# Small weights and head biases laid out on the host with the contraction first, in a two-layer transformer kernel

**Trace summary.** How to read it: one execution, slowest core, us unless ns; L and a number is a source line. 1 busy time by engine, 2 the same in 40 slices (tenths; PEclk the granted TensorE clock), 3 DMA queues, 4 the chain that set the end, 5 groups by cost and what they waited for, 6 DMA issues and landing times.

```text
span 427.7 us, 8922 instructions
## 1 busy us (share of the span) xinstructions
PE 422.6 (99%) x3096; PEld 380.7 (89%) x3096; DVE 311.3 (73%) x913; ACT 248.8 (58%) x676; POOL 169.2 (40%) x293
## 2 busy tenths in 40 slices
PE   8999999999999999999999999999999999999997
PEld 8888889999999999999999999999997777567897
DVE  5967576787787988887877776748589995588442
ACT  4666651886868788787868687433414622463120
POOL 3232001655455455545455530101167106799100
PEclk9999999999999999999999999999999999999999
DMA  6740011501010101010000000000099952999002
GB/s 206 182 130 2 0 51 49 196 3 51 2 51 0 51 3 49 2 33 20 2 2 2 2 2 2 25 14 14 14 295 298 306 153 75 246 306 280 7 14 86
DMA packets 42026, 34.45 MB, mean 81 GB/s; under 512 B 6736, under 2 KB 40192, under 8 KB 41984
## 3 DMA queue, kind: packets, MB, share of 16 engines
q1 hardware_dynamic: 41600, 32.85, 27.1%
q0 software_dynamic: 384, 1.05, 0.9%
HBM read 31.80 MB, written 2.10 MB: 79 GB/s over the span
## 4 chain that ended last, share of the span: by engine, by line
PE 98%; ACT 1%; issue 0%; DVE 0%; POOL 0%; POOLq 0%; DVEq 0%
PE bank L965 22%; PE bank L966 22%; PE bank L967 22%; PE bank L1163 5%; PE bank L1175 3%; PE bank L1154 3%; PE bank L1396 2%; PE bank L1363 2%; PE bank L1407 2%; PE bank L1383 2%; PE bank L1408 2%; PE bank L1205 2%; PE bank L1053 1%; PE bank L1312 1%; PE bank L1015 1%; PE bank L1351 1%
## 5 line engine op out<-in xcount | busy, mean ns | idle before, releaser
L601 POOL TENSOR_TENSOR arena<-arena,rinv 128x384 f32<-128x384 f32 x64 | 52.9, 827 | 81.2 <-DVE rinv L1680 81.2
L965 PE MATMUL bank<-XTl,WA 128*128 128x512 f32 (+1 forms) x126 | 51.9, 412 | 0.0
L967 PE MATMUL bank<-XTh,WA 128*128 128x512 f32 (+1 forms) x126 | 49.1, 390 | 0.0
L966 PE MATMUL bank<-XTh,WA 128*128 128x512 f32 (+1 forms) x126 | 49.1, 389 | 0.0
L791 ACT ACTIVATE PT<-bank 128x256 fp32r<-128x256 f32 x64 | 24.4, 381 | 34.2 <-PE bank L1163 34.1
L1684 DVE TENSOR_TENSOR PT<-bank,PT 128x256 fp32r<-128x256 f32 x64 | 27.2, 425 | 18.8 <-ACT arena L792 18.7
L965 PE MATMUL bank<-WA,XTh 128*128 128x256 f32 x128 | 38.3, 299 | 0.0
L966 PE MATMUL bank<-WA,XTl 128*128 128x256 f32 x128 | 35.7, 279 | 0.0
L967 PE MATMUL bank<-WA,XTh 128*128 128x256 f32 x128 | 35.7, 279 | 0.0
L592 POOL CAST Q<-arena 128x128 fp32r<-128x128 f32 x64 | 18.6, 290 | 37.6 <-PE bank L967 37.6
L1672 DVE CUSTOM_DVE_ANT_0 arena<-bank,posm 128x128 f32<-128x128 f32 x64 | 18.1, 283 | 20.9 <-PE bank L967 20.8
(11 more groups left out here) (345 smaller groups left out, 1471.2 us busy)
## 6 DMA issues: line engine op xcount, KB each, us to landing
arena<-in_L_ffn_Wg SPq DMA_DIRECT2D x6, 704.0 KB, 7.9
arena<-in_L_ffn_Wu SPq DMA_DIRECT2D x6, 704.0 KB, 10.1
arena<-in_L_ffn_Wd SPq DMA_DIRECT2D x6, 512.0 KB, 7.4
arena<-in_L_attn_Wk SPq DMA_DIRECT2D x8, 256.0 KB, 2.6
arena<-in_L_attn_Wv SPq DMA_DIRECT2D x8, 256.0 KB, 3.5
arena<-in_L_attn_Wo SPq DMA_DIRECT2D x1, 2048.0 KB, 9.2
arena<-in_L_ffn_Wd SPq DMA_DIRECT2D x6, 192.0 KB, 7.4
arena<-in_L_attn_Wq SPq DMA_DIRECT2D x4, 256.0 KB, 4.5
```

The lines of the kernel that those rows point to most:

```text
L601: pool.tensor_tensor(pr, pr, r[:, :, None].to_broadcast([P, 3, P]), ALU.mult).then_inc(s_p, 1)
L965: pe.matmul(dst, wh, xl, start=start, stop=False)
L966: pe.matmul(dst, wl, xh, start=False, stop=False)
L967: return pe.matmul(dst, wh, xh, start=False, stop=stop)
```

**Timings so far.**

| | us |
|---|---|
| time, median of 3 | 430.81 |
| the profiled execution's own time | 429.98 |
| its span | 427.7 |
| PE busy | 422.6 (99%), 3096 matmuls |
| PE weight loads busy | 380.7 (89%) |
| DVE busy | 311.3 (73%) |
| ACT busy | 248.8 (58%) |
| POOL busy | 169.2 (40%) |
| PE idle with a named releaser | 1.6 (ident), 0.7 (XTh), 0.2 (PT) |

**Computes.**

```python
xn = layernorm(x)
q, k, v = xn @ Wq + bq, xn @ Wk + bk, xn @ Wv + bv          # 256 -> 2048: 16 heads of 128
attn0 = causal_softmax(q k^T / sqrt(128)) v @ Wo + bo
h = silu(xn @ rw1.T + rb1)                                  # router, 64 hidden
logits = (h @ rw2.T + rb2)[:, :16] + gates                  # top 2 of 16
ffn0 = xn @ W.T + bias + einsum(einsum(xn, A) * coeff, B)   # 16 experts of rank 16
x = x + attn0 + ffn0
xn = layernorm(x)
qkv = xn @ weight_qkv.T                                     # 256 -> 384, 16 heads of 16, 4 kv heads
attn1 = causal_softmax(...) @ weight_proj.T
ffn1 = experts(xn, Wr, Wg, Wu, Wd) + shared(xn, Wsg, Wsu, Wsd) * sigmoid(xn @ Wse)   # top 4 of 32
out = x + attn1 + ffn1
```

**Patch.** The host hands over transposed copies of W, rw1, rw2, A, B and weight_proj, the three head biases as one 128 x 48 array, and weight_qkv, Wr and Wse as one 256 x 417 array. The loads are contiguous rows of these. All turns of weights and biases on TensorE go. B2, projT, R2T and VC are loaded straight in place; the others are split by ScalarE and VectorE from the staged copy in SBUF.

```diff
+            sp.dma_start(VC[:], a["head_biases"]).then_inc(s_vb, 16)
...
+            sp.dma_start(stR, rows_first(a["L0_ffn_rw1"])).then_inc(s_r, 16)
             sp.wait_ge(s_pad, 3)
+            sp.dma_start(R2T[0:HID, :], a["L0_ffn_rw2"]).then_inc(s_r, 16)
...
-            sp.dma_start(stA, a["L0_ffn_A"].rearrange("(o e) r i -> (e r) o i", o=2)).then_inc(s_sw, 16)
-            for o in range(2):
-                sp.dma_start(stB[:, o], a["L0_ffn_B"][:, P * o:P * o + P, :].rearrange("e p r -> p e r")).then_inc(s_sw, 16)
-            sp.dma_start(stQKV, two(a["L1_attn_weight_qkv"])).then_inc(s_sw, 16)
+            sp.dma_start(stW, rows_first(a["L0_ffn_W"])).then_inc(s_sw, 16)
+            sp.dma_start(stA, rows_first(a["L0_ffn_A"])).then_inc(s_sw, 16)
+            sp.dma_start(B2, rows_first(a["L0_ffn_B"])).then_inc(s_sw, 16)
+            sp.dma_start(stQ, rows_first(a["second_layer_in"])).then_inc(s_sw, 16)
+            sp.dma_start(projT[:], rows_first(a["L1_attn_weight_proj"])).then_inc(s_sw, 16)
...
@@ ScalarE
-            act.wait_ge(s_t, 2)
             act.wait_ge(s_pad, 3)
-            nc.scalar.activation(R1T[:, :, 0:HID], pb[5][:, 0:2 * HID]..., ACT.Copy).then_inc(s_tc, 1)
-            nc.scalar.activation(R2T[0:HID, :], pb[5][0:HID, 256:256 + E0], ACT.Copy).then_inc(s_tc, 1)
+            act.wait_ge(s_r, 80)
+            nc.scalar.activation(R1T[:, :, 0:HID], stR, ACT.Copy).then_inc(s_tc, 1)
...
-                    for i, dst in enumerate((WTh[:], ATh[:], B2)):
-                        weight_copy(3 + i, dst.rearrange("p c n -> p (c n)"), pb[5 + i][:])
+                    weight_copy(WTh[:], stW, 5)
+                    weight_copy(ATh[:], stA, 5)
...
-                    weight_copy(6, QWh[:, 0, 0:QKV], pb[5][:, 0:QKV])
-                    weight_copy(7, QWh[:, 1, 0:QKV], pb[6][:, 0:QKV])
-                    act.wait_ge(s_bo, 96)
-                    nc.scalar.activation(QWh[:, :, QKV:QN - 1], QR[:], ACT.Copy).then_inc(s_tc, 1)
-                    weight_copy(8, projT[:].rearrange("p c n -> p (c n)"), pb[7][:])
+                    weight_copy(QWh[:, :, 0:QN - 1], stQ, 5)
@@ TensorE
-            pe.wait_ge(s_vb, 48)
-            pe.transpose(pb[6][:, 0:48], VB, ident[0:48, 0:48]).then_inc(s_t, 1)
             second_queries()
...
             queries(7)
-            router_turn()
             for n in range(8, 12):
                 queries(n)
             router_hidden()
             for n in range(12, 16):
                 queries(n)
             router_logits()
-            pe.wait_ge(s_sw, 96)
-            square(5, stW)
-            square(6, stA)
-            square(7, stBf)
-            for n in range(16, 24):
-                queries(n)
-            pe.wait_ge(s_tc, 5)
-            pe.wait_ge(s_tl, 3)
-            for c in range(C):
-                for o in range(3):
-                    ins = pe.transpose(pb[5 + c][:, P * o:P * o + P], stQKV[:, o, P * c:P * c + P], ident[:])
-                ins.then_inc(s_t, 1)
-            square(7, stP)
-            for n in range(24, 32):
+            for n in range(16, 32):
                 queries(n)
@@ VectorE
-            dve.wait_ge(s_t, 1)
-            nc.vector.tensor_copy(VC[:], pb[6][:, 0:48]).then_inc(s_vc, 1)
-            dve.wait_ge(s_vc, 1)
+            dve.wait_ge(s_vb, 16)
             nc.vector.tensor_scalar(bqs[:], VC[:, 0:H], SCALE, None, ALU.mult).then_inc(s_vc, 1)
...
-                    for c in range(C):
-                        weight_low(6 + c, QWl[:, c, 0:QKV], pb[5 + c][:, 0:QKV], QWh[:, c, 0:QKV])
-                    weight_low(8, QWl[:, :, QKV:QN - 1], QR[:], QWh[:, :, QKV:QN - 1])
+                    weight_low(4, QWl[:, :, 0:QN - 1], stQ, QWh[:, :, 0:QN - 1])
```

More of the change, by code:

```diff
@@ L118, in program @@
         VP = region(27648, 1024).rearrange("p (b n) -> p b n", b=B)
[L119 to L127, removed]
+        stW = Vf[:, 0:512].rearrange("p (c n) -> p c n", c=C)
+        stA = Vf[:, 512:1024].rearrange("p (c n) -> p c n", c=C)
+        stQ = Vf[:, 1024:1024 + C * (QN - 1)].rearrange("p (c n) -> p c n", c=C)
+        stR = Vf[:, 2816:2816 + C * HID].rearrange("p (c n) -> p c n", c=C)
         bo2 = Vf[:, 3264:3776].rearrange("p (o i) -> p o i", o=2)
@@ L140, in program @@
         QWl = nc.alloc_sbuf_tensor_at("QWl", [P, C, QN], FR, offset=at_xt + 4096)
-        QR = sb("QR", [P, C, E1 + 1])
         projT = sb("projT", [P, C, D])
@@ L273, in program @@
         s_xtl = sem("xt_low_ready")
-        s_t = sem("weights_transposed")
         s_tc = sem("transposed_weights_copied")
@@ L396, in program @@
         wv_t = a["L0_attn_Wv"].rearrange("(c p) n -> p c n", p=P)
-        two = lambda w: w.rearrange("(o p) i -> p o i", p=P)
-        row = lambda v, k: v.rearrange("(h d) -> h d", h=k)
+        rows_first = lambda w: w.rearrange("(c p) n -> p c n", p=P)
         def unit(u):
@@ L445, in _ @@
             load_wq_half(0, 1)
-            for i, n in enumerate(("bq", "bk", "bv")):
-                sp.dma_start(VB[16 * i:16 * i + 16, :], row(a["L0_attn_" + n], H)).then_inc(s_vb, 16)
+            sp.dma_start(VC[:], a["head_biases"]).then_inc(s_vb, 16)
             load_x(2)
@@ L451, in _ @@
             load_wq_half(1, 1)
-            sp.dma_start(stR1, a["L0_ffn_rw1"]).then_inc(s_r, 16)
-            sp.dma_start(stR2, a["L0_ffn_rw2"][0:E0, :]).then_inc(s_r, 16)
+            sp.dma_start(stR, rows_first(a["L0_ffn_rw1"])).then_inc(s_r, 16)
             sp.wait_ge(s_pad, 3)
+            sp.dma_start(R2T[0:HID, :], a["L0_ffn_rw2"]).then_inc(s_r, 16)
             sp.dma_start(rb1c[0:HID, :], a["L0_ffn_rb1"].rearrange("(p a) -> p a", a=1)).then_inc(s_r, 16)
@@ L457, in _ @@
             sp.dma_start(rg[:, 1], a["L0_ffn_gates"].partition_broadcast(P)).then_inc(s_r, 16)
-            sp.dma_start(stW, two(a["L0_ffn_W"])).then_inc(s_sw, 16)
-            sp.dma_start(stA, a["L0_ffn_A"].rearrange("(o e) r i -> (e r) o i", o=2)).then_inc(s_sw, 16)
-            for o in range(2):
-                sp.dma_start(stB[:, o], a["L0_ffn_B"][:, P * o:P * o + P, :].rearrange("e p r -> p e r")).then_inc(s_sw, 16)
-            sp.dma_start(stQKV, two(a["L1_attn_weight_qkv"])).then_inc(s_sw, 16)
-            sp.dma_start(stP, two(a["L1_attn_weight_proj"])).then_inc(s_sw, 16)
+            sp.dma_start(stW, rows_first(a["L0_ffn_W"])).then_inc(s_sw, 16)
[3 more added lines that the diff above has]
+            sp.dma_start(projT[:], rows_first(a["L1_attn_weight_proj"])).then_inc(s_sw, 16)
             sp.dma_start(bo2[:, 0], a["L0_attn_bo"].partition_broadcast(P)).then_inc(s_bo, 16)
@@ L467, in _ @@
                 sp.dma_start(WQv[:, g], wq_t[:, :, 512 * g:512 * g + 512]).then_inc(s_wq[g], 16)
-            for c in range(C):
-                sp.dma_start(QR[:, c, 0:E1], a["L1_ffn_Wr"][P * c:P * c + P, :]).then_inc(s_bo, 16)
-                sp.dma_start(QR[:, c, E1:E1 + 1], a["L1_ffn_Wse"][P * c:P * c + P, :]).then_inc(s_bo, 16)
             def load_kv(p):
@@ L568, in _ @@
             pool.tensor_tensor(WA[:, 1, 1, 512:1024], WQ[:, 1536:2048], WA[:, 1, 0, 512:1024].bitcast(F32), ALU.subtract).then_inc(s_wl, 1)
-            pool.wait_ge(s_bo, 96)
+            pool.wait_ge(s_bo, 32)
             step(pool.tensor_tensor(bo2[:, 0], bo2[:, 0], bo2[:, 1], ALU.add))
@@ L706, in _ @@
             first_high(1, 1)
-            act.wait_ge(s_vc, 2)
+            act.wait_ge(s_vc, 1)
             q_copy(0)
@@ L716, in _, with weight_copy @@
             q_copy(8)
-            def weight_copy(n, dst, src):
-                act.wait_ge(s_t, n)
+            def weight_copy(dst, src, loaded):
+                act.wait_ge(s_sw, 16 * loaded)
                 nc.scalar.activation(dst, src, ACT.Copy).then_inc(s_tc, 1)
-            act.wait_ge(s_t, 2)
             act.wait_ge(s_pad, 3)
-            nc.scalar.activation(R1T[:, :, 0:HID], pb[5][:, 0:2 * HID].rearrange("p (c n) -> p c n", c=C), ACT.Copy).then_inc(s_tc, 1)
-            nc.scalar.activation(R2T[0:HID, :], pb[5][0:HID, 256:256 + E0], ACT.Copy).then_inc(s_tc, 1)
+            act.wait_ge(s_r, 80)
+            nc.scalar.activation(R1T[:, :, 0:HID], stR, ACT.Copy).then_inc(s_tc, 1)
             q_copy(10)
@@ L734, in _ @@
                 if g == 1:
-                    act.wait_ge(s_r, 80)
                     for half in range(2):
@@ L979, in tokens_turn @@
                 ins.then_inc(s_xt, 1)
-            def router_turn():
-                pe.wait_ge(s_r, 80)
-                for c in range(C):
-                    pe.transpose(pb[5][:, HID * c:HID * c + HID], stR1[:, P * c:P * c + P], ident[0:HID, 0:HID])
-                pe.transpose(pb[5][0:HID, 256:256 + E0], stR2, ident[0:E0, 0:E0]).then_inc(s_t, 1)
             def router_hidden():
-                pe.wait_ge(s_tc, 2)
+                pe.wait_ge(s_tc, 1)
                 pe.wait_ge(s_tl, 1)
@@ L997, in router_logits @@
             def router_logits():
+                pe.wait_ge(s_r, 80)
                 pe.wait_ge(s_hs, 2)
-                pe.wait_ge(s_vc, 2)
```

(35 more changed lines are left out.)

**Forecast.** TensorE, busy 99% of the span, was taken to bound the kernel; the gain is its time removed less uncovered waits. 0.35 + 1.3 + 0.5 = 2.15 us gave 428.7 us, range 427.3 to 430.1.

**After the run.** About level: a run takes 0.32% less time than it did.

The changed kernel took 429.54 us (median of 18 runs, 428.51 to 430.55) beside 430.79 us for the kernel before (18 runs): a ratio of 0.9968, 95% interval 0.9960 to 0.9975. It is faster by 1.25 us by the medians. The profiled execution took 429.21 us with a span of 426.8 us.

What follows compares the result with a forecast made beforehand.

Steps and rivals of the forecast that it cites:

- the three terms: TensorE time kept: 0.35 us around unit 8, 1.3 us for the turns of W, A and B, 0.5 us for the last ten turns.
- Twelve turns ahead of unit 16: Turns of W, A and B, from 35.99 until the next unit at 37.28: 1.3 us, all of it counted.
- the slack that was claimed: Router's top-k chain and the copies behind it: about 2 us of slack in the five units that follow.
- Ten turns ahead of unit 24: Last ten turns: 1.08 us removed, some 0.6 us of wait comes back at unit 29, 0.5 kept.
- The turns around unit 8 and the turn of the biases: Router's turns and bias turn, some 0.6 us; low tokens allow at most 0.36 back at unit 8; 0.35 counted for both.
- unit 8 also needs the last low tokens, which VectorE finishes at 20.49: Limit at unit 8, which TensorE starts at 20.85: at most 0.36 us comes back there.
- Behind unit 31 TensorE sets the pace again, and nothing is added: After the last projection unit: TensorE sets the pace, so no further gain or loss is counted.
- The copies that now read and write SBUF take longer than out of PSUM: Strongest opposing case: both chains later, stalls at units 21 and 29 eat all gains plus 0.5 us, 431.3 us; slower 0.03.

**Why the range held, and why two of the three terms missed.**

Units are the 32 query projections, `queries(0)` to `queries(31)`; unit n needs the copy of unit n - 4 out of its bank. The main cause of the outcome: the change removes TensorE time, about 3 us of it, and less than half reaches the end, because TensorE runs into waits on VectorE. With all 26 turns put back as turns that nothing reads, the kernel took 431.43 us, ratio 1.0007 (0.9997 to 1.0018) to the kernel before: all of the gain is TensorE's time. The largest thing given back is a wait ahead of unit 29: the changed kernel needs 7.95 us from unit 24 to 29, and 7.00 with VectorE's work there moved out of the way, so the wait costs 0.95.

The forecast was 428.7 us, with a range of 427.3 to 430.1; measured 429.54. The saving was forecast at 2.15 us as 0.35 + 1.3 + 0.5, and was 1.25. Two of the three terms came out too high, and the range held because it was wide enough for both; that the changed kernel is also some 0.25 us shorter behind unit 29, which was not forecast, is luck.

**Twelve turns ahead of unit 16: 1.3 us forecast, 1.36 measured.** From unit 8 to 16 the trace has 15.07 us instead of 16.43. VectorE's router chain had the slack that was claimed: no wait appears in units 16 to 23.

**Ten turns ahead of unit 24: 0.5 us kept forecast, 0.12 measured.** The mechanism was right: ScalarE's high copy follows its table load, VectorE's low copy and the coefficients follow that, and the copy of unit 25 comes too late for unit 29. The turns were sized right: forecast 1.08 us, measured 1.07 (0.98 from unit 16 to 24, where 12.28 became 11.30, and 0.09 in the unit right behind the turns, 7.09 beside the undisturbed 7.00 from unit 24 to 29). What was mis-sized is the wait, forecast at 0.6 us and measured at 0.95. VectorE's pair of copies (units 25 and 27) began 6.68 us behind the start of ScalarE's table load (47.05, then 53.73) instead of 6.40 (48.50, then 54.90), which is 0.28 later and not 0.2; the copy took 1.07 us rather than 1.0; and unit 29 started 0.25 us behind the end of that copy (54.80, then 55.05), where the forecast let it start at once. Two runs show the wait from both sides. With ten turns put back alone the stretch from unit 24 to 29 took 7.07 us and the kernel 429.78, only 0.24 us more than without them; with VectorE's low copy and coefficients moved behind the copy of unit 27 the stretch fell to 7.00 us and the time to 427.71. That last fall is 1.8 us, and only 1.15 of it is located (0.95 in this stretch, 0.2 behind it).

**The turns around unit 8 and the turn of the biases: 0.35 us forecast for both, 0.2 to 0.5 us lost from unit 4 to 8.** This is the step that failed: "unit 8 also needs the last low tokens, which VectorE finishes at 20.49" took that end as fixed. It isn't. The change also dropped the loads of Wr and Wse, so GpSimd waited for 32 counts and not for 96, and its bias sum and eight additions moved from 27.8 us to 17.9 us. There they met VectorE's last two layer-norm tiles, which took 1.17 us instead of 0.74 (1.49 in a second trace of the same kernel), and the transposes, the high and the low tokens behind them slid. With one more wait that holds GpSimd back behind unit 11 the tiles took 0.73 us, the stretch from unit 4 to 8 fell from 7.15 to 7.43 down to 6.78, below the 6.95 of before, and the time from 429.87 to 428.94 (9 and 6 runs, which overlap). So the turns ahead of unit 8 were worth something, 0.17 us in these traces, and it was only hidden. It was also forecast too high: unit 8 doesn't start at the end of the low tokens but 0.15 us behind it (20.58, then 20.73; with GpSimd held back 21.16, then 21.31), which leaves 0.2 of the 0.35. What the turn of the biases ahead of unit 4 was worth isn't shown, since unit 4 starts up to 0.9 us apart in traces of kernels with the same first loads.

**"Behind unit 31 TensorE sets the pace again, and nothing is added"** holds, although the two traces seem to say otherwise. Against the profiled execution of before, the changed kernel loses 0.5 us at the first experts and 0.4 us ahead of the mixing, and that is why the spans differ by 0.9 us only. But that execution took 429.98 us, 0.8 under its kernel's median. With the turns kept and only VectorE's chain moved, an execution of 430.69 us waits 0.4 us at both places; it needs 1.74 us from the second expert group to its turn, the changed kernel 1.83, and the lucky execution of before 1.32. So those waits belong to the usual execution of either kernel. From unit 29 to the experts all traces with the new layouts are 0.2 to 0.4 us shorter (307.8 to 307.9 instead of 308.2). The difference grows in small steps between some 255 and 320 us, in the later attention units; where it comes from wasn't tried.

The sum from the usual traces: 0.2 to 0.5 lost, 1.36 and 1.07 removed, 0.95 waited, 0.25 gained later, which is 1.2 to 1.5 us, and 1.25 was measured.

**"The copies that now read and write SBUF take longer than out of PSUM"** was the way to the other side, and didn't come: the 512-column copies of W and A took 0.61 us on ScalarE and 0.68 to 0.69 on VectorE, beside 0.59 to 0.60 and 0.68 out of PSUM.

**What to carry to other kernels.**

Where one engine is busy 99%, work taken off it is worth its time only until the next engine's latest copy: for each piece removed, find the first later wait whose slack is smaller, and count the difference as lost; here a wait worth nothing before was worth 0.95 us after. Look through a diff for semaphore counts that fall: an engine off the path then starts earlier, and what it meets there is part of the price. And compare a profiled execution's own time with its kernel's median before charging a difference late in the trace to the change.

**What the runs showed of the hardware.**

- A pair of 128 x 256 fp32 `tensor_scalar` tiles on VectorE took 0.73 to 0.74 us alone and 1.17 to 1.62 us in the five traces in which GpSimd added two SBUF tiles beside it. In each of these traces the pair ended 0.14 to 0.15 us behind the end of an addition of GpSimd: in the changed kernel at 17.55 + 1.17 = 18.72, the addition at 17.85 + 0.73 = 18.58; in its second trace at 19.62, the addition at 19.48. The additions took 0.73 to 0.78 us, little more than the 0.74 to 0.75 us of the first one where it ran away from these tiles. By the Trainium skill ("SBUF — State Buffer", section "SBUF: two separate sides"), GpSimd and a VectorE instruction that runs in a two-port mode or has two SBUF inputs share one port pair as an exclusive lock: whichever starts first has it for its whole instruction, and the other blocks. The ends above agree with such a lock, with VectorE as the one that blocks; that these tiles, which have one tensor input, ran in a two-port mode is not seen in a trace.
- Denser loads didn't slow VectorE: with the loads of the changed kernel and GpSimd held back, the pair took 0.73 us.
- Unit 4 started anywhere from 13.6 to 14.5 us in the traces of kernels that share the first loads, with waits of up to 0.8 us for the first high tokens. The start differs between executions of one kernel too: 13.58 and 14.20 us in the two traces of the changed kernel, whose times were 429.21 and 430.13. That this start makes most of the changed kernel's spread of 2 us wasn't tested.
